# A four-layer graph network on one core: stage semaphores with numbers of their own, cleared inside the next block

**Profiler page.** One profiled execution on the slowest core, in us unless ns is written; L12 is line 12 of the kernel. 1 busy time (PEld: TensorE's weight loads), 2 busy tenths in 40 slices (PEclk: granted clock), 3 DMA queues, 4 the chain that ended last, 5 costly groups with the idle time before them and its releaser, 6 DMA issues. The chain is left out here.

```text
span 1191.8 us, 19356 instructions
## 1 busy us (share of the span) xinstructions
PE 1017.9 (85%) x7490; PEld 792.1 (66%) x7490; DVE 694.6 (58%) x1128; ACT 451.4 (38%) x763; POOL 253.2 (21%) x190
## 2 busy tenths in 40 slices
PE   4899974899996879979899999999999967378883
PEld 4688832799995657837468577685776845268882
DVE  4373266889894646034525446355463537699964
ACT  5641045666662521053323233332332223544532
POOL 1000002688882000020100000000000020167870
PEclk9799987899998998979799999999999988779997
DMA  7000010000000000050000000000000000000001
GB/s 295 7 1 1 1 37 0 2 1 0 0 1 29 2 0 1 1 160 1 1 1 1 1 0 0 0 0 0 0 0 1 1 18 3 0 2 1 0 2 48
DMA packets 14630, 18.40 MB, mean 15 GB/s; under 512 B 4346, under 2 KB 12434, under 8 KB 14556
## 3 DMA queue, kind: packets, MB, share of 16 engines
q1 hardware_dynamic: 14284, 17.20, 4.3%
q10 hardware_dynamic: 272, 0.26, 0.1%
HBM read 16.07 MB, written 1.39 MB: 15 GB/s over the span
## 5 line engine op out<-in xcount | busy, mean ns | idle before, releaser
L1216 DVE SCALAR_TENSOR_TENSOR gat8h_neg<-gat8h_row,gat_hj,g_AT 128x586 f16<-128x586 f32 (+1 forms) x176 | 146.9, 914 | 20.1 <-PE gat8h_ag L1072 15.6
L1063 PE MATMUL gat8h_ag<-gat8h_vv,gat8h_neg 128*128 128x260 f16 x792 | 146.1, 276 | 10.3 <-ACT gat8h_vv L1164 10.3
L1065 PE MATMUL gat8h_ag<-gat8h_vv,g_AT 128*128 128x130 f16 x792 | 141.2, 221 | 0.0
L2055 PE MATMUL steps_sums<-g_AT,ggnns_nm 128*128 128x512 f16 (+1 forms) x660 | 131.3, 358 | 7.5 <-DVE ggnns_nm L2280 4.8
L2082 PE MATMUL steps_gate<-steps_uv,ggnns_gw 128*128 128x512 f32 (+1 forms) x540 | 125.8, 372 | 0.0
L1434 DVE SCALAR_TENSOR_TENSOR gat3h_neg<-gat3h_row,gat_hj,g_AT 128x1354 f16<-128x1354 f32 x72 | 111.2, 1621 | 8.2 <-ACT gat3h_copied L1395 7.8
L2055 PEld LDWEIGHTS steps_sums<-g_AT,ggnns_nm 128*128 128x128 f16 x660 | 63.9, 99 | 72.2 <-DVE ggnns_nm L2280 5.9
L1307 PE MATMUL gat3h_ag<-gat3h_vv,gat3h_neg 128*128 128x132 f16 x968 | 95.3, 225 | 17.8 <-POOL gat3h_neg L1352 9.6
L2082 PEld LDWEIGHTS steps_gate<-steps_uv,ggnns_gw 128*128 128x128 f32 x540 | 95.6, 189 | 16.4
L1307 PEld LDWEIGHTS gat3h_ag<-gat3h_vv,gat3h_neg 128*128 128x128 f16 x968 | 90.8, 100 | 22.2 <-POOL gat3h_neg L1352 10.7
L1308 PE MATMUL gat3h_ag<-gat3h_vv,g_AT 128*128 128x66 f16 x968 | 94.4, 197 | 0.0
(11 more groups left out here) (372 smaller groups left out, 1850.7 us busy)
## 6 DMA issues: line engine op xcount, KB each, us to landing
cos_space<-in_adj_dram SPq DMA_DIRECT2D x6, 677.0 KB, 15.9
cos_early<-in_adj_dram SPq DMA_DIRECT2D x4, 677.0 KB, 10.7
out_dram<-g_x SPq DMA_DIRECT2D x5, 256.0 KB
g_x<-in_x_dram SPq DMA_DIRECT2D x2, 512.0 KB, 5.3
l_mw<-in_L_lin_dram SPq DMA_DIRECT2D x2, 512.0 KB, 4.1
pre_wst<-in_r_WT_dram SPq DMA_DIRECT2D x1, 768.0 KB, 6.9
pre_wst<-in_z_WT_dram SPq DMA_DIRECT2D x1, 768.0 KB, 8.7
pre_wst<-in_h_WT_dram SPq DMA_DIRECT2D x1, 768.0 KB, 8.8
```

Source lines behind the costliest of these rows:

```text
L1063: pe.matmul(out[:, 0:4 * V1], neg[c][:, t, off:off + 128], vv[e][:, t, 0:4, :], start=t == 0, stop=False)
L1065: pe.matmul(out[:, 2 * V1:4 * V1], g.AT[:, t, i * 128:(i + 1) * 128], vv[e][:, t, 4:6, :], start=False, stop=False)
L1216: dve.scalar_tensor_tensor(out=neg[c][:, t, 0:valid[c]], in0=line(c), scalar=hj[:, t, bass.ds(h, 1)], in1=g.AT[:, t, starts[c]:starts[c] + ...
L2055: mm = pe.matmul(sums[number[("sum", c, m)] % 2][:, 0:w], nm[p][:, t, f * 128:(f + 1) * 128], adj[:, t, a:a + w], start=t + p == 0, stop=t ...
```

**Old kernel.**

| | before |
|---|---|
| time, median of 3 runs | 1192.67 us (1192.65 to 1193.92) |
| the profiled execution's own time | 1193.63 us |
| its span | 1191.8 us, 19356 instructions |
| PE (TensorE) busy | 1017.9 us, 85% |
| DVE (VectorE) busy | 694.6 us, 58% |
| ACT (ScalarE) busy | 451.4 us, 38% |
| POOL (GpSimd) busy | 253.2 us, 21% |
| mean granted TensorE clock | 0.928 |
| L46 clears, L47 meetings in the span | 17 of each |

**Reference program.**

```python
def L0(h, adj, W):                      # cosine attention
    Wh = h @ W.T
    norms = norm(Wh, axis=1)
    sim = Wh @ Wh.T / (norms * norms.T + 1e-8)
    return softmax(where(adj > 0 or eye, sim, -inf)) @ Wh

def gat_heads(x, adj, W, a):            # graph attention
    Wh = einsum('nf,hfo->hno', x, W)
    e = leaky_relu(src(Wh)[:, :, None] + dst(Wh)[:, None, :], 0.2)
    return softmax(where(adj > 0, e, NEG)) @ Wh

def L1(x, adj, ...):                    # 8 heads of 64, then one head of 256, then an MLP
    x1 = elu(gat_heads(x, adj, W1, a1))
    out = elu(gat_heads(x1, adj, Wo, ao))
    return relu(out @ lin1_w + lin1_b) @ lin2_w + lin2_b

def L2(state, A, ...):                  # gated graph network
    for _ in range(5):
        a_in, a_out = A @ (state @ in_W.T + in_b), A.T @ (state @ out_W.T + out_b)
        r, z = sigmoid of [a_in, a_out, state] @ (r_W, z_W).T + bias
        h_hat = tanh([a_in, a_out, r * state] @ h_W.T + h_b)
        state = (1 - z) * state + z * h_hat
    return tanh(state @ o1_W.T + o1_b) @ o2_W.T + o2_b

def L3(x, adj, ...):                    # 8 heads of 32, then a batch norm
    return relu(batchnorm(gat_heads(x, adj, W, a)))

for L in (L0, L1, L2, L3):
    x = x + L(relu(layernorm(x)), adj, ...)
```

**Modification.** Semaphores are taken from four ranges of 32 numbers. A stage takes the lowest range that is neither in use (`busy`) nor left uncleared (`used`). When a stage ends its range goes to `used`, with no instruction and no meeting. When the next block is opened, GpSimd clears the ranges in `used`, one range instruction for each, ahead of its program of that block. `Branches` keeps both sides of an `If` starting from the same `used` list and joins the lists behind it. At the end of the program the ranges that are left are cleared and one meeting follows.

```diff
 class Scope:
+    FIRST, SIZE, RANGES = 124, 32, 4
+    busy, used = [], []
...
     def sem(self, name):
-        self.sems.append(self.nc.alloc_semaphore(f"{self.tag}_{name}"))
+        if self.range is None:
+            self.range = min(r for r in range(self.RANGES) if r not in Scope.busy + Scope.used)
+            Scope.busy.append(self.range)
+        assert len(self.sems) < self.SIZE
+        number = self.FIRST + self.SIZE * self.range + len(self.sems)
+        self.sems.append(self.nc.alloc_semaphore(f"{self.tag}_{name}", num=number))
         return self.sems[-1]
 
     def block(self):
 
-        self.ctx.callback(self.clear)
+        self.ctx.callback(self.leave)
+        for r in Scope.used:
+            self.nc.gpsimd.sem_clear(range(self.FIRST + self.SIZE * r, self.FIRST + self.SIZE * (r + 1)))
+        Scope.used = []
         return self.ctx.enter_context(self.nc.Block())
 
-    def clear(self):
-        self.nc.clear_and_free_semaphores(self.sems)
-        self.nc.all_engine_barrier()
+    def leave(self):
+        for sem in self.sems:
+            self.nc.release_semaphore(sem)
+        Scope.busy.remove(self.range)
+        Scope.used.append(self.range)
+
+    @staticmethod
+    def clear_all(nc):
+        for r in Scope.used:
+            nc.gpsimd.sem_clear(range(Scope.FIRST + Scope.SIZE * r, Scope.FIRST + Scope.SIZE * (r + 1)))
+        Scope.used = []
+        nc.all_engine_barrier()
+
+
+class Branches:
+
+
+    def __init__(self):
+        self.before = list(Scope.used)
+
+    def second(self):
+        self.left, Scope.used = Scope.used, self.before
+
+    def join(self):
+        Scope.used = sorted(set(Scope.used + self.left))
...
-        outer.callback(so.clear)
+        outer.callback(so.leave)
...
+        branches = Branches()
         with nc.If(long == 1):
             cosine_long(nc, g, adj, wh, nsq, pt)
         with nc.Else():
+            branches.second()
             rest_of_graph(nc, g, adj)
...
+        branches.join()
...
 def program(nc, d, out):
+    Scope.busy, Scope.used = [], []
...
             batchnorm_out(nc, g, val3, 8, 32, d["L3_gamma"], d["L3_beta"], out)
+        Scope.clear_all(nc)
```

More of the change, by code:

```diff
@@ L24 @@
 class Scope:
+    FIRST, SIZE, RANGES = 124, 32, 4
+    busy, used = [], []
     def __init__(self, nc, ctx, tag):
-        self.nc, self.ctx, self.tag, self.sems = nc, ctx, tag, []
+        self.nc, self.ctx, self.tag, self.sems, self.range = nc, ctx, tag, [], None
     def sb(self, name, shape, dt, side=None):
@@ L308, in by_partition, with fetch @@
     return dram.rearrange("(k p) o -> p k o", p=128)
-def fetch(block, s, loads):
+def fetch(block, loads, fetched):
     @block.sync
@@ L315, in _ @@
         if loads:
-            fetched = s.sem("fetched")
             for buffer, source in loads:
@@ L326, in layernorm_relu @@
         b = layernorm_buffers(s, [s.ps(f"tp{i}", [128, 512], F32) for i in range(3)])
+        fetched = s.sem("fetched")
         block = s.block()
-        fetch(block, s, loads)
+        fetch(block, loads, fetched)
         layernorm_programs(g, b, block)
```

**Effect.** Change in run time: -0.55%.

The changed kernel takes 1185.43 us in the median of 4 executions (1185.08 to 1190.27), the kernel before 1193.30 us: a ratio of 0.9945, 95% interval 0.9922 to 0.9968. On another chip, next to the experiments, it took 1189.25 us (6 executions, 1181.57 to 1190.40) against 1194.20 us: 0.9946, interval 0.9921 to 0.9970. By the medians it is faster by 8 us on the one chip and by 5 us on the other. (The ratios weigh all executions and lie near those of the means. The medians' own are 0.9934 and 0.9959, because longer and shorter executions of the changed kernel mix in different shares.)

The account below looks back on a forecast made before the run. Whichever engine bounds the stages, the stretch between them was taken as on the path: sixteen meetings save 7.4 to 8.5 us, clears return under 0.5 us, hidden code arrival might lose 2.5 us; expected 1184.4 us, range 1182.0 to 1187.8 us.

Parts of the forecast that it names:

- what stands between two meetings is on the path: Between stages every engine has stopped, so the clear and second meeting, removed at 16 of 17 places, count fully.
- one second meeting with its clear costs 0.46 to 0.53 us, 7.4 to 8.5 us in all: Between stages: 0.46 us from SyncE's waits, 0.5 us from VectorE's two releases; sixteen times gives 7.4 to 8.5 us.
- the upper end: Of the 7.4 to 8.5 us for sixteen meetings, 8.5 us was called likelier; the cosine attention's longest wait was 0.8 us.
- the sum's lower end: Sixteen second meetings between stages at 0.46 us each, 7.4 us in all.
- the 0.5 us for GpSimd: Clears moved ahead of GpSimd's program give back 0.1 to 0.2 us where its first operation is on the path, under 0.5 us.
- the clear comes back where GpSimd goes first: At starts such as the attention heads' selection matrices, the moved clear costs 0.1 to 0.2 us, under 0.5 us in all.
- code arriving at a stage's start is not hidden behind the meeting: At stage starts most code arrival begins after the second meeting; were it hidden there, some five starts would lose 2.5 us.
- nothing else changes: Across the kernel, the forecast counted meetings, moved clears and code arrival at stage starts, and called what is added small.

**Why the prediction was right in its mechanism and short of one term.**

The change took the second meeting of all engines, and the clear in it, from 16 places between stages, and the time fell from 1193.30 to 1185.43 us. The main cause of the gain is the meeting itself. All engines stand still between two stages, so its 0.33 us of drains and of events through GpSimd come straight off, sixteen times, 5.3 us. With a bare meeting (no clear in it) put back at the 16 places and everything else left as changed, the kernel took 1193.73 us, 0.9993 of the kernel before: the gain was gone. Its stretches without work between stages were 7.5 us longer in all, 5.3 us of it the sixteen meetings and 1.9 us code that arrived later at two starts. With two put back it took 1200.87 us, 1.0065 of before.

- *That what stands between two meetings is on the path.* It held. The gaps between stages, from the last work of one on any engine to the first work of the next, add up to 23.9 us before and 15.5 us after; with one bare meeting back they were 23.0 us, with two 28.4 us.
- *That one second meeting with its clear costs 0.46 to 0.53 us, 7.4 to 8.5 us in all.* Right in size for the block at which it was read, 0.54 us, but the upper end, which was taken as the likelier, was too high. At most places 0.43 to 0.49 us came off, at four starts 0.26 to 0.30 us. The gaps shrank by 8.4 us, of which the batch norm's start gave 2.05 us where its meeting had lasted 0.51 us; the rest there, 1.5 us, was code that arrived sooner. That leaves 6.9 us for meetings and clears together, what the sum's lower end gives with the 0.5 us for GpSimd taken off. The clear's share is the smaller one: moved alone, with the meeting kept, it shortened the gaps by 0.9 us.
- *That the clear comes back where GpSimd goes first.* It held: the three starts at which GpSimd builds the selection matrices of the attention heads saved 0.28 to 0.30 us where others saved 0.45 us. It holds at one more start, which the prediction didn't name: ahead of the gated steps TensorE waits for GpSimd's first semaphore event, and it began 0.3 us after the last release in place of 0.1 us, so that 0.26 us came off. A clear of 32 numbers took 0.20 us against 0.11 us for a stage's own.
- *That code arriving at a stage's start is not hidden behind the meeting.* It held for VectorE at the first elu, which began 3.07 us after the last release before the change and 3.15 us after it; that wait starts at the branch behind the last meeting. By the Trainium skill, "Runtime: NRT & Kernel Launch", section "Instruction fetch mechanics", a taken branch to a target outside the engine's present instruction window has to fetch it by DMA before the engine goes on. The traces fit this, without settling it: behind that branch instruction DMAs of 8 and 16 KB begin 1.1 to 1.4 us after the release and VectorE's work follows at 3 us. At the second elu such DMAs begin as late, but VectorE is at work after 0.7 us. That late code is what the engines wait for stays a reading; the profile shows nothing else that VectorE waited for there.
- *That nothing else changes.* This is the step that failed. The sum had no term for TensorE's clock. In the profiled execution the stages took 5.0 us longer (0.8 us of it because the batch norm's stage is counted from TensorE's first work, which came sooner than VectorE's; 0.9 us lies ahead of the first place that changed), and PE (TensorE) was busy 1023.7 us in place of 1017.9 us with the same matmuls. In the prelude of the first attention, the stage ahead of its heads, the granted clock was 0.88 in place of 0.91, PE was busy 1.54 us longer and the stage took 1.5 us more; a repeat of the changed kernel showed it again, at 0.87. It isn't the changed kernel's instructions as such that make that stage longer: the kernel before, the one with only the numbers changed and those with one and two bare meetings back took 34.95 to 34.97 us for it, the changed one twice, one with drains and one with three meetings a place 36.5 to 36.7 us. In the one execution the 1.5 us lay in a stretch from 17 us into the stage on, in which 14 matmuls took 8.77 us at a clock of 0.64 in place of 7.27 us at 0.79, the 17 us ahead of it being alike. In the other they lay in the stage's first 3.6 us, at 0.55 in place of 1.00. So the stretches at 1.2 GHz, the lower of the clock's two levels, fall elsewhere on the work from kernel to kernel and from execution to execution. That the changed gaps move them is how I read it; shorter gaps aren't needed for it, as the kernel with three meetings a place, with the longest gaps, has the long prelude too. No run set the clock apart from the gaps. In long executions (clock 0.926) that left 1189 to 1190 us, in others (0.931) 1185 to 1186 us.

The predicted 1184.4 us, with 1182.0 to 1187.8 us around it, holds the median of the first chip, 1185.43 us. It does not hold the 1189.25 us of the second, though the ratio is the same there, 0.9946. That the first median fell so close was in part luck: 1.5 us of what the gaps gave was code that arrived sooner, which the sum didn't have, and three of the four executions on the first chip were short ones (clock 0.931), while four of the six on the second were long ones (0.926 to 0.927).

That the semaphores' numbers have a part was tried: with the numbers changed and clear and meeting in their old place the kernel took 1194.26 us, 1.0000 of before. That drains or shifted code could bring the time back was tried too: with a drain on each engine at the 16 places and no meeting it took 1190.58 us, 0.9971 of before, the gaps 1.1 us longer. About 2 us of that difference from the changed kernel stay unexplained within overlapping intervals.

**What to carry to other kernels.**

Where a program is a chain of stages, count the meetings of all engines between them and read one off as the time between an engine's two releases: here 0.33 us bare, 0.43 to 0.54 us with a clear in the middle at most places, all of it on the path. Give neighbouring stages separate semaphores, so that clearing is one engine's business in the next stage, and not the one's whose first work, or first semaphore event, the others wait for. Set a term in the sum, or a wider range, for the clock of TensorE and for code that arrives after a branch, as a few instructions more or less between stages moved them here by 3 us at one start and by 5 us over the stages, against 8 us saved.

**What the runs showed of the hardware that was not expected.**

- A few instructions more between stages moved a late start from one place to another, which looks like code arriving late. At the starts of the two elus and of the batch norm, behind a branch, VectorE began either about 0.7 us or 3.0 to 3.8 us after the last release: the second elu 0.68 us before and 3.38 us with a third meeting in each place, the batch norm 3.79 us before and 0.68 us with it. There TensorE still began 3.5 us after the release (3.55 us before), so the engines pay apart from each other.
- TensorE's clock is not fixed by the program: over ten executions of the changed kernel its mean share went from 0.926 to 0.935 and the time from 1190.4 to 1181.6 us. The kernel before ranged from 0.924 to 0.930 and 1192.0 to 1197.0 us, there without so plain an order: 0.929 stood beside 1193.1 us and beside 1195.4 us.
- A third meeting at 16 places, 0.33 us each, cost 12.7 us in the median and not 5.3 us: 5.5 us in the gaps, most of the rest in stages at a lower clock, as the heads of 32 with 2.6 us more of PE's busy time for the same 1960 matmuls (0.88 in place of 0.91).
